# VectorE's order in the load stage of an adjacency network: low halves ahead of a scaling, one diagonal later, two scales taken over from GpSimd

## The chip, the cores and the metric

The kernel runs on one core of a Trainium2 chip. The metric is the device time of one execution in microseconds. The engines are TensorE (PE, with its weight loads listed as PEld), VectorE (DVE), ScalarE (ACT), GpSimd (POOL) and SyncE (SP), which issues the transfers of this kernel.

## What is computed

`x` is 2048x256, `adj` a symmetric-pattern 2048x2048 matrix in float32. Six graph layers are followed by a seventh of another kind:

```python
def gcn_layer(adj, x, w):
    return jax.nn.relu(adj @ (x @ w))

h = jnp.maximum(_layernorm(x), 0.0)
z = gcn_layer(adj, h, W1)      # 256 -> 128
z = gcn_layer(adj, z, W2)      # 128 -> 128
z = gcn_layer(adj, z, W3)      # 128 -> 64
z = gcn_layer(adj, z, W4)      # 64 -> 128
z = gcn_layer(adj, z, W5)      # 128 -> 128
z = gcn_layer(adj, z, W6)      # 128 -> 256
x = x + z
h = jnp.maximum(_layernorm(x), 0.0)
# adj_norm = D^-1/2 (adj + I) D^-1/2, D the row sums of adj + I
x = x + jax.nn.relu(adj_norm @ h @ W)
```

## The kernel before

**Storage.** The transposed adjacency matrix stays on the chip for all layers as two float16 halves, `at_hi` and `at_lo`, each 128 x 16 x 2048. Its 2048 rows are 16 blocks of 128 (NC = 16), and a block is a row piece of 128 x 2048. Blocks arrive in float32, 1 MB each, in `ring`, which has four slots; block c uses slot c % 4.

**The load stage** does layer 1 while the matrix comes in. For each block c the engines have these duties:

- SyncE (`load_columns`) issues the load of block c once `l1_mm` says that TensorE and `a_lo` says that VectorE are done with block c - 4. So the low halves of block c - 4 are the last to free a slot.
- ScalarE first takes `column_sums(c)` (line 373): absolute values into a bfloat16 scratch, and the sum of each row in `rowsum`. Its order is sums of c + 1, then `high_halves(c)` (line 380), which scales block c to float16 and needs `ascale` of block c. After the high halves of block 8 it copies the first two table rows out of PSUM (`tab_copy`, line 386), after those of block 13 the third, and after those of block 15 the fourth.
- The scale of a block (a power of two, from the row sum) is made by `column_scale(c)`. GpSimd has its own form of five small instructions (lines 321 to 325) and does blocks 0 to 13; VectorE has one of three (lines 610 to 613) and does blocks 14 and 15. Either raises `a_scale`, on which the high halves wait.
- VectorE does `low_halves(c)` (line 627, two inputs in SBUF and a scale): the block times its scale less the high half. Between them it does the layer normalization of the pieces of x (`ln_stats`, `centred`), copies transposed pieces of x out of PSUM (`hT_taken`), scales the products with W1 (`z1_scaled`, line 601, from PSUM), and makes `diagonals(g)` (line 635), which `tab_rows(g)` on TensorE spreads into a row of scales.
- TensorE multiplies each block in float32 (`columns`, later `last_columns`, line 1058): eight instructions for a block, two for each 128 x 512 product. It also transposes x (`transposes`), multiplies it by W1 (`first_z`, line 1052), and adds the absolute values over the rows in bfloat16 (`row_sums`, line 1081).

x is taken in six pieces; `z1_scaled(4)` is that of blocks 8 to 11 and `z1_scaled(5)` that of blocks 12 to 15. TensorE's `columns(8)` waits for the former (`z1_ready` 5), and the last four blocks wait for the latter (`z1_ready` 6).

**All orders are written out by hand.** Each engine runs its own list, and semaphores with constant counts join them. VectorE's list around the change is: low halves 5, `z1_scaled(4)`, low halves 6, `diagonals(1)`, low halves 7, statistics of piece 5, low halves 8, `hT_taken(5)`, low halves 9, `z1_scaled(5)`, low halves 10, `diagonals(2)`, low halves 11, 12, scale of 14, low halves 13. Then it takes the first result out of PSUM (`evacuate(1, 0, True)`, line 658), does the scale of 15, `diagonals(3)`, the maxima and the bounds of layer 2, and low halves 14 and 15 between further results.

TensorE's list from block 11 on is: `columns(11)`, row sums of 8 to 11, `tab_rows(2)`, the products of blocks 12 and 13 for the first two quarters of the result, row sums of 12 and 13, the products of 14 for these quarters, those of 15, quarter 2 of blocks 12 and 13, row sums of 14 and 15, `small_a(1, 0)` (line 1153: the first quarter times W2, which needs what `evacuate` wrote), and the remaining quarters with `small_a` between them. At `unit(2, ...)` layer 2 begins.

Of the kernel before, what the change touches and what calls it, by code (L numbers as in the profile page):

```python
# [46 lines left out]
def adjacency_net(nc, x, adj, adj_t, w1, w2, w3, w4, w5, w6, w7, out):  # L47
    N, D = x.shape
    NC = N // P
# [11 lines left out]
    with ExitStack() as ctx:  # L61
# [231 lines left out]
        @block.gpsimd  # L293
        def _(pool):
            nc.gpsimd.memset(half[:, :], -0.5).then_inc(consts, 1)
            nc.gpsimd.memset(ones[:, :], 1.0).then_inc(consts, 1)
            nc.gpsimd.memset(eye[:, :], 0.0).then_inc(pool_step, 1)
            pool.wait_ge(pool_step, 1)
            nc.gpsimd.affine_select(out=eye[:, :], in_=eye[:, :], compare_op=ALU.not_equal, fill=1.0, base=0,
                                    pattern=[[-1, P]], channel_multiplier=1).then_inc(consts, 1)  # L300
            nc.gpsimd.memset(mirror[:, :], MIRROR).then_inc(consts, 1)
            pool.wait_ge(consts, 4)
            pool_steps = [1]

            def pool_then(ins):

                pool_steps[0] += 1
                ins.then_inc(pool_step, 1)
                pool.wait_ge(pool_step, pool_steps[0])

            def deviations(p):

                a, b = pieces[p]
                pool.wait_ge(ln_var, p + 1)
                nc.gpsimd.tensor_tensor(rstd[:, a:b], var[:, a:b], half[:, a:b], ALU.pow).then_inc(ln_pow, 1)

            def column_scale(c):

                c = slice(c, c + 1)
                pool.wait_ge(abs_done, c.stop)  # L320
                nc.gpsimd.tensor_scalar(colz[:, c], rowsum[:, c], TINY, TO_HALF, ALU.max, ALU.mult)  # L321
                pool_then(nc.gpsimd.tensor_scalar(colk[:, c], rowsum[:, c], TINY, TO_HALF * ONE_BIT, ALU.max, ALU.mult))
                pool_then(nc.gpsimd.tensor_tensor(colz[:, c], colk[:, c], colz[:, c], ALU.subtract))
                pool_then(nc.gpsimd.tensor_tensor(ainv[:, c], colk[:, c], colz[:, c], ALU.subtract))
                nc.gpsimd.tensor_tensor(ascale[:, c].bitcast(I32), mirror[:, :], ainv[:, c].bitcast(I32),  # L325
                                        ALU.subtract).then_inc(a_scale, 1)

            deviations(0)
            deviations(1)
            for c in range(NC - 2):  # L330
                column_scale(c)
                if c in (0, 1, 5, 9):
                    deviations({0: 2, 1: 3, 5: 4, 9: 5}[c])
            pool_then(nc.gpsimd.partition_all_reduce(spare[:, 0:1], half[:, 0:1], P, RMAX))
            pool.wait_ge(red_done, 1)
            nc.gpsimd.partition_all_reduce(redm[:, 0:3], red[:, 0:3], P, RMAX).then_inc(redm_done, 1)
            for l in range(4):
                pool.wait_ge(zmax_done, l + 1)
                nc.gpsimd.partition_all_reduce(gmax[:, l + 2:l + 3], zmax[:, l + 2:l + 3], P,
                                               RMAX).then_inc(gmax_done, 1)  # L340
                if l == 0:
                    pool.wait_ge(wmax_done, 1)
                    nc.gpsimd.partition_all_reduce(wall[:, :], wmax[:, :], P, RMAX).then_inc(wmax_done, 1)
            pool.wait_ge(deg_sum, 1)
            nc.gpsimd.tensor_tensor(dcol[:, :], t16[:, :], half[:, :], ALU.pow).then_inc(deg_pow, 1)
            pool.wait_ge(zmax_done, 5)
            nc.gpsimd.partition_all_reduce(gmax[:, 6:8], zmax[:, 6:8], P, RMAX).then_inc(gmax_done, 1)
            nc.gpsimd.tensor_tensor(spare[:, :], half[:, 0:CG], half[:, 0:CG], ALU.mult).then_inc(pool_step, 1)
            pool.wait_ge(pool_step, pool_steps[0] + 1)
            nc.gpsimd.tensor_tensor(spare[:, :], spare[:, :], half[:, 0:CG], ALU.pow).then_inc(pool_step, 1)  # L350
            with pool.Fori(0, G) as g:
                pool.wait_ge(ln_var, g + (len(pieces) + 1))
                nc.gpsimd.tensor_tensor(rstd[:, bass.ds(g * CG, CG)], var[:, bass.ds(g * CG, CG)],
                                        half[:, 0:CG], ALU.pow).then_inc(ln_pow, 1)
# [188 lines left out]
        def _(dve):  # L543
            steps = [0]

            def step(ins):

                steps[0] += 1
                ins.then_inc(dve_step, 1)
                dve.wait_ge(dve_step, steps[0])  # L550
# [54 lines left out]
            def column_scale(c):  # L605

                c = slice(c, c + 1)
                dve.wait_ge(abs_done, c.stop)
                dve.wait_ge(a_scale, c.start)
                step(nc.vector.tensor_scalar(colz[:, c], rowsum[:, c], TINY, TO_HALF, ALU.max, ALU.mult))  # L610
                step(nc.vector.tensor_scalar(ainv[:, c].bitcast(I32), colz[:, c].bitcast(I32), EXPONENT, None,
                                             ALU.bitwise_and))
                nc.vector.reciprocal(ascale[:, c], ainv[:, c]).then_inc(a_scale, 1)

            def hT_taken(p):

                a, b = pieces[p]
                dve.wait_ge(hT_mm, p + 1)
                nc.vector.tensor_copy(hT[:, a:b, :], work01[:, 0:(b - a) * D].rearrange(
                    "p (c f) -> p c f", c=b - a)).then_inc(hT_done, 1)  # L620

            def low_halves(c):

                dve.wait_ge(a_hi, c + 1)
                if c >= CG:
                    dve.wait_ge(r_mm, c // CG if c < NC - 2 else 5)
                nc.vector.scalar_tensor_tensor(out=at_lo[:, c, :], in0=ring[:, c % CG, :], scalar=ascale[:, c:c + 1],  # L627
                                               in1=at_hi[:, c, :], op0=ALU.mult, op1=ALU.subtract).then_inc(a_lo, 1)
# [137 lines left out]
            for c in range(NC - 2):  # L766
                if c == 5:
                    diagonals(0)
                    hT_taken(4)
                if c == 7:  # L770
                    diagonals(1)
                if c == 9:
                    hT_taken(5)
                if c == 11:
                    diagonals(2)
                if c == 2:
                    weight_norms()
                if c % 4 == 2 and c < 12:
                    z1_scaled(c // 4 + 3)
                low_halves(c)  # L780
                if c in (3, 7):
                    ln_stats(c // 4 + 4)
                    centred(c // 4 + 4)
                if c == NC - 4:
                    column_scale(NC - 2)
            dve.wait_ge(tab_ready, 1)
            evacuate(1, 0, True)
            column_scale(NC - 1)
# [232 lines left out]
        def _(pe):  # L1021
# [54 lines left out]
            def row_sums(cs):  # L1076

                for c in cs:
                    pe.wait_ge(abs_done, c + 1)
                    for t in range(G):  # L1080
                        last = nc.tensor.matmul(work[32 * t:32 * t + 32, 2, :], onesb[:, 0:32],
                                                abs_of(c)[:, t * IT:(t + 1) * IT], start=c == 0, stop=c == NC - 1)
                last.then_inc(r_mm, 1)

            def tab_rows(g):

                pe.wait_ge(diag_ready, g + 1)
                pe.wait_ge(hT_done, 5 if g < 2 else 6)
                if g == 3:
                    pe.wait_ge(tab_ready, 2)  # L1090
                nc.tensor.matmul(work[:, TAB_BANK[g], :], onesb[:, :], diag[:, g % 2, :], start=True,
                                 stop=True).then_inc(tab_mm, 1)
# [153 lines left out]
            first_z(5)  # L1246
            columns(11)
            row_sums(range(8, 12))
            tab_rows(2)

            def last_columns(its, cs):

                for c in cs:
                    pe.wait_ge(row_in[c % CG], 16 * (c // CG) + 16)
                for it in its:
                    for c in cs:
                        done = first_product(c, it)
                    if cs[-1] == NC - 1:
                        done.then_inc(acc_done, 1)

            pe.wait_ge(z1_ready, 6)
            last_columns((0, 1), (12, 13))
            row_sums((12, 13))
            last_columns((0, 1), (14,))
            last_columns((0, 1), (15,))
            last_columns((2,), (12, 13))
# [112 lines left out]
```

## Time and profile before

| | us |
|---|---|
| median of 3 runs | 372.87 (372.35 to 373.74) |
| the profiled execution, its own time | 372.86 |
| its span in the trace | 371.0 |
| PE busy | 363.6 (98% of the span) |
| DVE busy | 167.8 (45%) |
| ACT busy | 158.2 (43%) |
| POOL busy | 47.2 (13%) |
| granted TensorE clock, mean | 0.998 of full speed |

The load stage is the first 84.6 us of the span. A row of a timeline gives the start of a piece of work, its time, the engine, the line of the kernel, the operation, the output and the inputs, and in square brackets how long the engine had been idle before it and what ended that. The time of a TensorE piece has a modelled end: the distance from one start to the next tells more than the time itself.

### The profile page before, as it was taken

The page shows a single profiled execution, that of the slowest core. Times are in us where ns is not written, and L with a number is a line of the kernel's source. Part 1 is how long each engine was busy: PE and PEld are TensorE (multiplying, and loading weights), DVE is VectorE, ACT ScalarE, POOL GpSimd, SP SyncE. Part 2 cuts the span into 40 slices and gives each one's busy share as a digit, 9 for nine tenths or more (in the row PEclk, how much of TensorE's full clock was granted, in tenths as well). Part 3 has the DMA queues.
Part 4 walks back from the last instruction along what each step waited for, and adds up shares of the span by engine and source line. Part 5 has one row for each costly group of instructions (what it writes and reads, how often), then busy time and mean ns, then how long its engine had stood idle before and what let it go on. Part 6 is the DMA issues. An engine that isn't in the chain of part 4 may idle for free.

```text
span 371.0 us, 5071 instructions
## 1 busy us (share of the span) xinstructions
PE 363.6 (98%) x1894; PEld 183.4 (49%) x1896; DVE 167.8 (45%) x374; ACT 158.2 (43%) x197; POOL 47.2 (13%) x100
## 2 busy tenths in 40 slices
PE   7999999999999999999999999999999999999995
PEld 7554545355444444444544444554555555544552
DVE  3688988599523154554351531345562320311112
ACT  2899889871334565545600000132325420411301
POOL 2445764310000000000003001011100000000000
PEclk9999999999999999999999999999999999999999
DMA  7996675513266546435000000000000010010101
GB/s 236 384 318 249 226 241 217 223 30 119 108 226 228 208 187 230 178 112 219 2 0 0 0 0 3 0 2 0 1 0 2 0 58 0 23 35 0 58 0 57
DMA packets 10324, 38.77 MB, mean 104 GB/s; under 512 B 961, under 2 KB 6081, under 8 KB 6337
## 3 DMA queue, kind: packets, MB, share of 16 engines
q1 hardware_dynamic: 10304, 38.51, 28.8%
q8 instruction: 13, 0.21, 0.2%
q14 instruction: 7, 0.05, 0.0%
HBM read 36.41 MB, written 2.10 MB: 104 GB/s over the span
## 4 chain that ended last, share of the span: by engine, by line
PE 82%; ACT 5%; DVE 4%; issue 3%; POOL 3%; DMA 3%; POOLq 0%; DVEq 0%; ACTq 0%; SPq 0%
PE acc L1110 19%; PE acc L1112 19%; PE acc L1111 19%; PE acc L1136 8%; PE acc L1141 4%; PE acc L1058 3%; DMA ring<-in_adj_t 3%; ACT at_hi L380 2%; DVE at_lo L627 2%; ACT at_lo L373 2%; PE work L1025 1%; POOL colz L321 1%; PE acc L1153 1%; PE work L1314 1%; PE work L1160 1%
## 5 line engine op out<-in xcount | busy, mean ns | idle before, releaser
L1110 PE MATMUL acc<-at_lo,z_hi 128*128 128x512 f16 (+1 forms) x256 | 97.0, 379 | 0.0
L1111 PE MATMUL acc<-at_hi,z_lo 128*128 128x512 f16 (+1 forms) x256 | 97.0, 379 | 0.0
L1112 PE MATMUL acc<-at_hi,z_hi 128*128 128x512 f16 (+1 forms) x256 | 97.0, 379 | 0.0
L627 DVE SCALAR_TENSOR_TENSOR at_lo<-ring,ascale,at_hi 128x2048 f16<-128x2048 f32 x16 | 37.5, 2346 | 6.2 <-ACT at_hi L380 6.1
L1112 PEld LDWEIGHTS acc<-at_hi,z_hi 128*128 128x128 f16 x256 | 25.0, 98 | 30.2
L1110 PEld LDWEIGHTS acc<-at_lo,z_hi 128*128 128x128 f16 x256 | 25.1, 98 | 27.9 <-issue 0.4
L1111 PEld LDWEIGHTS acc<-at_hi,z_lo 128*128 128x128 f16 x256 | 25.0, 98 | 27.6
L380 ACT ACTIVATE at_hi<-ring,ascale 128x2048 f16<-128x2048 f32 x16 | 31.8, 1992 | 2.6 <-POOL ascale L325 2.6
L1136 PE MATMUL acc<-at_hi,z_hi 128*128 128x512 f16 x128 | 31.2, 380 | 0.0
L1058 PE MATMUL acc<-ring,z_lo 128*128 128x512 f32 x64 | 29.4, 597 | 1.1 <-DMA ring<-in_adj_t 0.9
L429 ACT ACTIVATE ring<-ring 128x2048 f32<-128x2048 f32 x16 | 30.4, 1901 | 0.0
L1058 PE MATMUL acc<-ring,z_hi 128*128 128x512 f32 x64 | 29.0, 598 | 0.2 <-DVE z_hi L601 0.2
L373 ACT ACTIVATE at_lo<-ring 128x2048 bf16<-128x2048 f32 x14 | 26.6, 1901 | 2.6 <-DMA ring<-in_adj_t 2.5
L1110 PE MATMUL acc<-at_lo,ring 128*128 128x512 f16 x64 | 24.3, 379 | 0.0
L1111 PE MATMUL acc<-at_hi,ring 128*128 128x512 f16 x64 | 24.3, 379 | 0.0
L1112 PE MATMUL acc<-at_hi,ring 128*128 128x512 f16 x64 | 24.3, 379 | 0.0
L658 DVE SCALAR_TENSOR_TENSOR zT<-acc,tabrow 128x512 f32<-128x512 f32 x12 | 8.3, 689 | 31.5 <-PE acc L1112 31.0
L1136 PEld LDWEIGHTS acc<-at_hi,z_hi 128*128 128x128 f16 x128 | 11.3, 98 | 15.4 <-issue 4.3
L422 ACT ACTIVATE z_hi<-work,mm 128x512 f32 x4 | 2.7, 687 | 36.8 <-PE work L1195 36.8
L1058 PEld LDWEIGHTS acc<-ring,z_lo 128*128 128x128 f32 x64 | 11.6, 190 | 13.6 <-issue 11.3
L1058 PEld LDWEIGHTS acc<-ring,z_hi 128*128 128x128 f32 x64 | 11.6, 190 | 13.0 <-issue 13.0
L486 ACT ACTIVATE ring<-xs,nbias,rstd 128x256 f32<-128x256 f32 x16 | 8.3, 589 | 20.4 <-DVE nbias L969 20.4
(234 smaller groups left out, 437.5 us busy)
## 6 DMA issues: line engine op xcount, KB each, us to landing
ring<-in_adj SPq DMA_DIRECT2D x16, 1024.0 KB, 4.8
ring<-in_adj_t SPq DMA_DIRECT2D x15, 1024.0 KB, 4.8
xs<-in_x SPq DMA_DIRECT2D x3, 512.0 KB, 10.7
out<-xs SPq DMA_DIRECT2D x3, 512.0 KB, 3.0
ring<-in_adj_t SPq DMA_DIRECT2D x2, 512.0 KB, 5.7
xs<-in_x SPq DMA_DIRECT2D x2, 256.0 KB, 4.8
w7s<-in_L_gnn_W SPq DMA_DIRECT2D x1, 256.0 KB, 3.5
out<-xs SPq DMA_DIRECT2D x1, 256.0 KB, 2.2
```

Source lines behind the costliest of these rows:

```text
L373: nc.scalar.activation(abs_of(c), ring[:, c % CG, :], ACT.Abs, accum_out=rowsum[:, c:c + 1]).then_inc(abs_done, 1)
L380: nc.scalar.activation(at_hi[:, c, :], ring[:, c % CG, :], ACT.Copy, scale=ascale[:, c:c + 1]).then_inc(a_hi, 1)
L429: nc.scalar.activation(again[b % 2], again[b % 2], ACT.Copy, accum_out=degree[:, b:b + 1]).then_inc(deg_row, 1)
L486: return nc.scalar.activation(dst, xs[:, k:k + 1, :], ACT.Relu, scale=r[:, k:k + 1], bias=n[:, k:k + 1])
L627: nc.vector.scalar_tensor_tensor(out=at_lo[:, c, :], in0=ring[:, c % CG, :], scalar=ascale[:, c:c + 1], in1=at_hi[:, c, :], op0=ALU.mult, ...
L658: ins = nc.vector.scalar_tensor_tensor(out=d, in0=src, scalar=0.0, in1=t, op0=ALU.max, op1=ALU.mult)
L1058: return nc.tensor.matmul(acc[:, it * IT:(it + 1) * IT], z1_of(c), ring[:, c % CG, it * IT:(it + 1) * IT], start=c == 0, stop=c == NC - 1)
L1110: nc.tensor.matmul(out_, zh, b, start=first, stop=False)
L1111: nc.tensor.matmul(out_, zl, a, start=False, stop=False)
L1112: return nc.tensor.matmul(out_, zh, a, start=False, stop=last)
L1136: nc.tensor.matmul(out_, z_hi[:, (l - 1) % 2, j, :], at_hi[:, j, i], start=j == 0, stop=False)
L1141: done = nc.tensor.matmul(out_[half, :], z_hi[:, (l - 1) % 2, j, 0:Q], at_lo[:, j, i], start=False, stop=j >= NC - 2)
```

## The change

In VectorE's list of the load stage the low halves of blocks 6 and 10 now come ahead of `z1_scaled(4)` and `z1_scaled(5)`; the order at block 2 stays. `diagonals(2)` moves from behind low halves 10 to behind low halves 11. The scales of blocks 12 and 13 go from GpSimd to VectorE, which does that of block 12 behind `z1_scaled` at block 10, and that of 13 behind low halves 11; that of 14 stays behind low halves 12. On TensorE `tab_rows(2)`, which needs the third diagonals, moves from ahead of the products of blocks 12 and 13 to behind the row sums of these blocks.

```diff
@@ GpSimd
             deviations(1)
-            for c in range(NC - 2):
+            for c in range(NC - 4):
                 column_scale(c)
@@ VectorE
                 if c == 9:
                     hT_taken(5)
-                if c == 11:
+                if c == 12:
                     diagonals(2)
                 if c == 2:
                     weight_norms()
-                if c % 4 == 2 and c < 12:
+                if c == 2:
+                    z1_scaled(3)
+                low_halves(c)
+                if c in (6, 10):
                     z1_scaled(c // 4 + 3)
-                low_halves(c)
                 if c in (3, 7):
                     ln_stats(c // 4 + 4)
                     centred(c // 4 + 4)
-                if c == NC - 4:
-                    column_scale(NC - 2)
+                if c >= NC - 6 and c < NC - 3:
+                    column_scale(c + 2)
@@ TensorE
             row_sums(range(8, 12))
-            tab_rows(2)
...
             last_columns((0, 1), (12, 13))
             row_sums((12, 13))
+            tab_rows(2)
             last_columns((0, 1), (14,))
```

## Rows read from the trace of the kernel before

**Rows 1.** The waits of PE, 20 to 84.5 us: total us, times, longest.
```profile
PE acc L1058 <- DMA ring<-in_adj_t: 0.9, 1, 0.9
PE acc L1153 <- DVE zT L658: 0.2, 1, 0.2
```

**Rows 2.** The waits of PE, 84 to 371 us, same columns.
```profile
PE acc L1331 <- DVE zT L996: 0.6, 1, 0.6
```

**Rows 3.** The timeline of PE, 46 to 77 us.
```profile
46.68 3.70 PE L1058 MATMUL acc<-ring,z_lo 128*128 128x512 f32 x8
...
64.91 3.60 PE L1058 MATMUL acc<-ring,z_lo 128*128 128x512 f32 x8 [0.16 <-issue]
68.44 0.40 PE L1081 MATMUL work<-z_hi,onesb 128*32 128x512 bf16 x4
...
68.98 1.98 PE L1058 MATMUL acc<-ring,z_lo 128*128 128x512 f32 x4
71.86 3.70 PE L1058 MATMUL acc<-ring,z_lo 128*128 128x512 f32 x8 [0.89 <-DMA ring<-in_adj_t]
...
76.44 1.16 PE L1153 MATMUL acc<-wts,zT 128*128 128x128 f32 x8 [0.22 <-DVE zT L658]
```

**Rows 4.** The timeline of ACT, 49 to 70 us.
```profile
49.38 2.00 ACT L380 ACTIVATE at_hi<-ring,ascale 128x2048 f16<-128x2048 f32 x1 [1.01 <-POOL ascale L325]
51.29 1.06 ACT L386 ACTIVATE tabrow<-work 128x512 bf16<-128x512 f32 x2
52.25 1.91 ACT L373 ACTIVATE at_lo<-ring 128x2048 bf16<-128x2048 f32 x1
...
61.71 1.99 ACT L380 ACTIVATE at_hi<-ring,ascale 128x2048 f16<-128x2048 f32 x1
64.04 1.91 ACT L373 ACTIVATE z_lo<-ring 128x2048 bf16<-128x2048 f32 x1 [0.34 <-DMA ring<-in_adj_t]
...
67.61 2.00 ACT L380 ACTIVATE at_hi<-ring,ascale 128x2048 f16<-128x2048 f32 x1 [1.57 <-POOL ascale L325]
```

**Rows 5.** The timeline of DVE, 42 to 76 us.
```profile
42.45 1.13 DVE L601 TENSOR_SCALAR z_lo<-work,rstd 128x128 f32<-128x128 f32 x4 [0.81 <-PE work L1052]
43.49 2.34 DVE L627 SCALAR_TENSOR_TENSOR at_lo<-ring,ascale,at_hi 128x2048 f16<-128x2048 f32 x1
...
56.30 2.34 DVE L627 SCALAR_TENSOR_TENSOR at_lo<-ring,ascale,at_hi 128x2048 f16<-128x2048 f32 x1
60.45 1.13 DVE L601 TENSOR_SCALAR z_lo<-work,rstd 128x128 f32<-128x128 f32 x4 [1.81 <-PE work L1052]
...
64.35 2.35 DVE L627 SCALAR_TENSOR_TENSOR at_lo<-ring,ascale,at_hi 128x2048 f16<-128x2048 f32 x1
...
71.91 0.14 DVE L610 TENSOR_SCALAR colz<-rowsum 128x1 f32<-128x1 f32 x1
...
...
73.43 2.35 DVE L627 SCALAR_TENSOR_TENSOR at_lo<-ring,ascale,at_hi 128x2048 f16<-128x2048 f32 x1 [0.99 <-ACT at_hi L380]
```

**Rows 6.** The timeline of POOL, 42 to 65 us.
```profile
42.60 0.19 POOL L325 TENSOR_TENSOR ascale<-mirror,ainv 128x1 int32<-128x1 int32 x1
44.58 1.32 POOL L321 TENSOR_SCALAR colz<-rowsum 128x1 f32<-128x1 f32 x1 [1.79 <-ACT at_lo L373]
...
46.59 2.23 POOL L323 TENSOR_TENSOR colz<-colk,colz 128x1 f32<-128x1 f32 x1
...
59.34 0.19 POOL L324 TENSOR_TENSOR ainv<-colk,colz 128x1 f32<-128x1 f32 x1
...
61.90 2.61 POOL L321 TENSOR_SCALAR colz<-rowsum 128x1 f32<-128x1 f32 x1 [2.10 <-ACT z_hi L373]
```

**Rows 7.** Line 258's one DMA issue in 65 to 68 us, and its landing.
```profile
L258 SPq DMA_DIRECT2D ring<-in_adj_t x1: 327/327/327, 66.8 to 66.8; - x1
DMA to landing us min/median/max: 5.0/5.0/5.0
```

**Rows 8.** The landings of all 15 issues of line 258.
```profile
DMA to landing us min/median/max: 4.6/4.8/11.8
```

## The prediction

> **What bounds the kernel now.** I read the page first: PE is busy for 98% of the span at full clock. A change in the order of VectorE can then pay only where PE stands idle, so the next view is PE's waits. The reader is to see how few there are: in the load stage 0.9 us for a block of the matrix and 0.2 us for the first result [rows 1], and in the 286 us behind it one wait of 0.6 us at the very end [rows 2]. Everything behind the load stage is paced by PE and only shifts with it. So the gain has a ceiling, and it lies between 64.9 and 76.4 us.
>
> PE's timeline gives that ceiling. The same work is done twice there: eight float32 instructions and the row sums of two blocks. The first time it takes 68.98 - 64.91 = 4.07 us from start to start; the second time, from the arrival of block 15 to `small_a(1, 0)`, it takes 76.44 - 71.86 = 4.58 us [rows 3]. So 0.51 us are lost behind block 15 (the row sums of 15 wait for ScalarE, the first result for VectorE). Ahead of it the four instructions of block 14 start at 68.98. Eight take 68.44 - 64.91 = 3.53 us, so four take 1.76, and block 15 could begin at 70.74, but begins at 71.86 [rows 3]: 1.12 us lost to the transfer. Ceiling: 0.51 + 1.12 = **1.63 us**, 0.44% of 372.86.
>
> **Why block 15 is late.** Its load is issued at 66.8 and lands 5.0 us later [rows 7]. It is issued when low halves 11 end, which start at 64.35 [rows 5]. These wait for nothing of their own: VectorE comes to them late, from `z1_scaled(5)` at 60.45, for which it had idled 1.81 us, low halves 10, and the third diagonals [rows 5]. ScalarE's high halves of 11 start at 61.71 [rows 4] and end at 63.70, the earliest moment for low halves 11. The other loss starts with the high halves of block 12: ScalarE waits 1.57 us for GpSimd's scale, until 67.61 [rows 4]. GpSimd's first instruction for it starts at 61.90 and takes 2.61 us, where an unhindered one takes 0.19 [rows 6]: it stands for as long as VectorE's low halves run. The same shows at block 8: started at 44.58, one instruction of 2.23 us, and ScalarE waits 1.01 us until 49.38 [rows 4, 6].
>
> **Block 6 moved.** Low halves 6 no longer stand behind `z1_scaled(4)`, for which VectorE idled 0.81 us [rows 5]. They begin when low halves 5 end, near 41.6 in place of 43.49; `z1_scaled(4)` (1.04 us from start to start [rows 5]) then runs from 43.9 to 44.9. Who waits for it is `columns(8)` on PE, which starts at 46.68 [rows 3], so it costs nothing; the cover is 1.8 us. What it brings: GpSimd, which starts the scale of block 8 at 44.58 [rows 6], finds no low halves in its way until 46.4. The scalings from PSUM do not hold GpSimd: its instruction at 42.60 took 0.19 us beside the scaling that started at 42.45 [rows 5, 6]. Five instructions at some 0.27 us from start to start, with at most 0.6 us beside `diagonals(1)`, end before 46.5. ScalarE's high halves of 8 then start at 48.3 and not at 49.38. Not all of this 1.1 us survives: the table copies behind them must wait for PE's `tab_rows`, which end near 50.8, so the copies end near 51.5, and the sums of block 10 start there and not at 52.25 [rows 4]. **ScalarE is 0.7 us earlier from here**, on blocks that are in time already. High halves 10 stand three ScalarE instructions of 1.9 us behind the start of these sums: they begin at 57.25 in place of 57.95 and end at 59.24. Block 10's load goes out 2 us earlier too; nobody waits for it.
>
> **Block 10 moved.** Low halves 10 start at 59.27 instead of behind the scaling. They free block 14's slot near 61.6 in place of 63.8. `z1_scaled(5)` follows until 62.65; PE asks for it at 64.7 (64.91 [rows 3] less the 0.22 us of `tab_rows(2)`), cover 2 us. But here the move meets GpSimd. Its scale of block 11 has its fourth instruction at 59.34 [rows 6] (it cannot be earlier, as low halves 9 hold GpSimd from 56.30 to 58.6 [rows 5]). Now the low halves have started 0.07 us before it. By the instructions of 2.23 and 2.61 us [rows 6] it stands until 61.6, and the fifth ends near 61.9. High halves 11 then start at 61.9, not at the 61.03 that ScalarE's earlier order would allow: against the 61.71 of before [rows 4] that is no gain at all. So low halves 11 start when these end, at 63.9 in place of 64.35: **0.45 us earlier**.
>
> The Trainium skill, SBUF — State Buffer, "Who interferes with whom", has it that a VectorE instruction with two SBUF inputs and a GpSimd instruction that reads SBUF exclude each other for a whole instruction, and that the one issued first wins. The 2.23 and 2.61 us agree. By that rule the sum is the 1.1 us below; if the two only shared the port it would be the ceiling.
>
> **Scales of 12 and 13.** Each is three small VectorE instructions. The first of such three takes 0.14 us [rows 5]; with some 0.05 between them I take 0.55 us for all, and 1 us as the upper end. That of 12 runs from 62.7 to 63.2, in the time in which VectorE would wait for high halves 11: free. That of 13 runs behind low halves 11, together with `diagonals(2)` (about 0.7 us) until 67.5 (estimates; the upper end is 67.9); low halves 12 need high halves 12, done at 67.9: free with a cover of 0.4 us. Moving the diagonals off the path of low halves 11 is part of the 0.45 us. What the scale of 12 brings is ScalarE's 1.57 us: high halves 12 follow the sums of 13 at 65.94 (64.04 plus 1.9; block 13's load is where it was, since low halves 9 are). So low halves 13 start at 71.75 in place of 73.43 [rows 5], `evacuate`, 0.7 us behind their 2.3, ends near 74.7, and the sums of 15, two instructions behind high halves 13, end near 74.1. Both are before PE needs them (71.2 plus 3.53, and the row sums behind). The 0.51 us are gone.
>
> **`tab_rows(2)` moved.** It is one instruction of 0.22 us, taken out ahead of 64.91 and put in ahead of 68.98; it now waits for diagonals ready at 67.5, asked for at 68.7. PE waits for block 15 afterwards in any case. Cost 0.
>
> **Sum.** Block 15: low halves 11 0.45 us earlier. The landing itself was 5.0 us [rows 7], with a median of 4.8 and a smallest of 4.6 [rows 8]; I take 4.8, so another 0.2. PE starts block 15 at 71.86 - 0.65 = 71.2, still 0.5 us after it could. Behind it 0.5 are saved. Total 0.65 + 0.5 = **1.15 us**: 372.86 - 1.15 = 371.7. The profiled execution is 0.01 us from the median of the runs, so the same figure stands for both. Forecast's own range: landings from 4.6 to 5.3 us, 371.5 to 372.2; the upper end is block 13's, whose sums start at 64.04 [rows 4], 5.4 us after low halves 9 ended at 58.64 [rows 5], where for block 15 the same distance is 5.2 (66.69 to 71.86).
>
> **Rivals.**
>
> 1. *GpSimd is not caught at block 11* (its fourth and fifth instructions get in first, or low halves 10 come 0.5 us later, which happens if block 8's scale is still caught). With high halves 11 at 61.03 and low halves 11 at 63.2 the loss to block 15 shrinks to nothing: the ceiling, 372.86 - 1.63 = 371.2. For it: the margin is 0.07 us out of steps good to 0.2. Against: any start of low halves 10 between 58.8 and 59.6 catches an instruction, and if they come later ScalarE has gained nothing either.
> 2. *Only the end gains.* The transfer lands as late as before (in 5.3 us, with GpSimd caught longer than by low halves 10 alone), and only the 0.5 us behind it are saved: 372.4. For it: nothing in rows 4 puts high halves 11 earlier than before.
> 3. *Slower: the catch moves up a block.* If ScalarE's sums of 10 come so late that GpSimd's scale of block 10 is unfinished at 56.30 when low halves 9 start [rows 5], it stands to 58.6 and ends near 60; the scale of 11 then ends only behind low halves 10 (60.9 to 63.2), high halves 11 run 63.5 to 65.5, and block 15's load goes out at 67.9, 1.1 us later than before. Less the 0.2 + 0.5 that are saved, that is +0.4: 373.3. It needs the sums of 10 to end after 55, where I have 53.5; each further us costs one.
> 4. *ScalarE and GpSimd keep their times, the change only shuffles idle time*: 372.9. The 1.57 us wait speaks against it; it ends with its cause.
>
> **How the numbers follow.** Forecast 0.46 (371.7), rival 1 0.22 (371.2), rival 2 0.17 (372.4), rival 3 0.06 (373.3), rival 4 0.05, other 0.04. Range 370.9 to 372.9: it takes in rivals 1 and 2 with 0.3 us for the scatter of the runs and leaves out rival 3. Half a per cent, 1.86 us, is about what a measurement of this kernel can tell from no change; the ceiling of 1.63 us lies inside it. So faster by more needs a loss that PE's waits don't show: 0.08. Slower by more needs rival 3 four times over: 0.03. Within: 0.89.
>
> **What would show it.** ACT's wait of 1.57 us for the scale of block 12 gone, high halves 12 near 65.9; GpSimd's fourth instruction of block 11 at 2.2 us; high halves 11 at 61.9 and low halves 11 at 63.9; block 15 on PE near 71.2 with a wait of some 0.3 to 0.5 us; `small_a(1, 0)` near 75.3, with no wait for `zT`; behind that a trace shifted by the same amount. Wrong would be a wait of PE for `z1_ready` or the diagonals, or a start of layer 2 that moves by another amount than `small_a(1, 0)`.

## The result, and the profile after

The changed kernel takes 371.56 us (median of 7, 371.02 to 372.04) against 372.80 us (median of 7, 372.35 to 373.74): ratio 0.9972, 95% interval 0.9959 to 0.9984. The medians differ by 1.24 us; the ratio by itself stands for 1.04 us and its interval for 0.6 to 1.5. That is faster, and by less than half a per cent. The profiled execution took 371.2 us with a span of 369.4. Line numbers on TensorE are two higher than before: line 1058 is now 1060, 1153 is 1155.

TensorE's waits after the change, 20 to 84 us (engine, line, releaser; total us, times, longest), to set beside [rows 1]:

```profile
PE acc L1060 <- DMA ring<-in_adj_t: 0.2, 1, 0.2
PE acc L1060 <- issue: 0.2, 1, 0.2
```

The wait for the first result is gone, the one for block 15 is down from 0.9 to 0.2 us. TensorE's timeline, beside [rows 3]:

```profile
46.08 3.70 PE L1060 MATMUL acc<-ring,z_lo 128*128 128x512 f32 x8
...
63.10 1.05 PE L1083 MATMUL work<-at_lo,onesb 128*32 128x512 bf16 x16
64.08 3.70 PE L1060 MATMUL acc<-ring,z_lo 128*128 128x512 f32 x8
...
68.48 1.88 PE L1060 MATMUL acc<-ring,z_lo 128*128 128x512 f32 x4 [0.16 <-issue]
70.59 3.70 PE L1060 MATMUL acc<-ring,z_lo 128*128 128x512 f32 x8 [0.22 <-DMA ring<-in_adj_t]
...
74.76 1.16 PE L1155 MATMUL acc<-wts,zT 128*128 128x128 f32 x8
```

The first line matters for reading the others. Block 8 starts at 46.08 where it started at 46.68: 0.60 us earlier, and so does every product back to block 0, which the change does not touch. TensorE's whole list lies 0.60 us earlier in this execution, and its times after the change need 0.60 added before they are set beside those of before. Then block 15 starts at 71.19 (71.86 before) and `small_a(1, 0)` at 75.36 (76.44). Layer 2 starts at 82.91, with the offset 83.51, where it was 84.59: **1.08 us** by the order of the work. From there to the end the trace has 286.49 us (286.41 before): nothing is gained or given back later.

The other engines are shifted by less. ScalarE's sums of block 8, which the change does not touch either, start 0.32 us earlier than before (the first row is the trace before, the second the trace after):

```profile
42.49 1.91 ACT L373 ACTIVATE at_lo<-ring 128x2048 bf16<-128x2048 f32 x1 [1.04 <-DMA ring<-in_adj_t]
42.17 1.91 ACT L373 ACTIVATE at_lo<-ring 128x2048 bf16<-128x2048 f32 x1 [1.00 <-DMA ring<-in_adj_t]
```

VectorE's low halves 5 start 0.29 us earlier (39.29 and 39.00). So 0.60 added to a time of these engines sets it against TensorE, which is what the gain is read from; against their own work before, about 0.3 is the right offset.

ScalarE after the change, beside [rows 4]:

```profile
44.53 2.00 ACT L380 ACTIVATE at_hi<-ring,ascale 128x2048 f16<-128x2048 f32 x1 [0.36 <-POOL ascale L325]
...
48.33 1.99 ACT L380 ACTIVATE at_hi<-ring,ascale 128x2048 f16<-128x2048 f32 x1
50.22 1.05 ACT L386 ACTIVATE tabrow<-work 128x512 bf16<-128x512 f32 x2
51.18 1.90 ACT L373 ACTIVATE at_lo<-ring 128x2048 bf16<-128x2048 f32 x1
...
61.32 2.00 ACT L380 ACTIVATE at_hi<-ring,ascale 128x2048 f16<-128x2048 f32 x1 [0.31 <-POOL ascale L325]
63.23 1.89 ACT L373 ACTIVATE z_lo<-ring 128x2048 bf16<-128x2048 f32 x1
...
65.12 1.99 ACT L380 ACTIVATE at_hi<-ring,ascale 128x2048 f16<-128x2048 f32 x1
```

ScalarE's waits of 1.01 us (block 8) and 1.57 us (block 12) are gone; 0.36 us for the scale of block 7 and 0.31 us for that of block 11 are new. GpSimd shows why, beside [rows 6]:

```profile
39.28 2.14 POOL L321 TENSOR_SCALAR colz<-rowsum 128x1 f32<-128x1 f32 x1
41.48 2.20 POOL L322 TENSOR_SCALAR colk<-rowsum 128x1 f32<-128x1 f32 x1
...
58.74 0.19 POOL L324 TENSOR_TENSOR ainv<-colk,colz 128x1 f32<-128x1 f32 x1
59.01 2.27 POOL L325 TENSOR_TENSOR ascale<-mirror,ainv 128x1 int32<-128x1 int32 x1
```

and VectorE, beside [rows 5]:

```profile
39.00 4.61 DVE L627 SCALAR_TENSOR_TENSOR at_lo<-ring,ascale,at_hi 128x2048 f16<-128x2048 f32 x2
43.52 1.12 DVE L601 TENSOR_SCALAR z_lo<-work,rstd 128x128 f32<-128x128 f32 x4
...
58.89 2.35 DVE L627 SCALAR_TENSOR_TENSOR at_lo<-ring,ascale,at_hi 128x2048 f16<-128x2048 f32 x1 [0.85 <-ACT at_hi L380]
61.16 1.12 DVE L601 TENSOR_SCALAR z_lo<-work,rstd 128x128 f32<-128x128 f32 x4
...
63.35 2.35 DVE L627 SCALAR_TENSOR_TENSOR at_lo<-ring,ascale,at_hi 128x2048 f16<-128x2048 f32 x1 [0.63 <-ACT at_hi L380]
```

Low halves 5 and 6 now run back to back (4.61 us), and GpSimd's first two instructions for block 7 stand behind one each. At block 11 low halves 10 start at 58.89, 0.12 us ahead of the scale's fifth instruction, which then takes 2.27 us.

### The profile page after: what moved, and what is told of

Read it like the earlier page. It is cut to its first block, busy times and chain, and to the rows that moved or that the text cites. A ratio compares the mean times of both kernels' runs of the same rounds, so it can differ in the third digit from the quotient of the medians.

```text
span 369.4 us, 5069 instructions
## 1 busy us (share of the span) xinstructions
PE 362.8 (98%) x1894; PEld 182.7 (49%) x1896; DVE 168.7 (46%) x380; ACT 158.2 (43%) x197; POOL 44.8 (12%) x90
## 4 chain that ended last, share of the span: by engine, by line
PE 83%; ACT 6%; DMA 3%; POOL 3%; DVE 2%; issue 2%; POOLq 0%; DVEq 0%; SPq 0%; ACTq 0%
PE acc L1112 19%; PE acc L1113 19%; PE acc L1114 19%; PE acc L1138 8%; PE acc L1060 4%; PE acc L1143 4%; ACT at_lo L373 3%; DMA ring<-in_adj_t 3%; ACT at_hi L380 3%; PE work L1027 1%; DVE at_lo L627 1%; PE acc L1155 1%; PE work L1316 1%; PE work L1163 1%; PE work L1164 1%
```

## The experiments

Since a median of this kernel scatters by half a microsecond and more, most of what follows is read from the stage in the trace. The first four expectations use the distance from block 4's first product to layer 2; it turned out to take in a stretch that depends on when the loads begin (shown below), so from then on the measure starts at TensorE's row sums of blocks 8 to 11, called **the stage** here. Both ends are in the timelines: before 63.70 and 84.59, after 63.10 and 82.91. The columns count from the start of these row sums, in us:

| kernel | row sums of 8 to 11 start at | low halves 11 | block 15 on PE | `small_a(1, 0)` | layer 2 (the stage) | timed ratio to before, 95% |
|---|---|---|---|---|---|---|
| before | 63.70 | 0.65 | 8.16 | 12.74 | 20.89 | |
| before, again | 63.22 | 0.64 | 7.96 | 12.44 | 20.59 | |
| after | 63.10 | 0.25 | 7.49 | 11.66 | 19.81 | 0.9972, 0.9959 to 0.9984 |
| after, again | 63.05 | 0.14 | 7.41 | 11.59 | 19.74 | |
| scales alone | 63.69 | 1.10 | 8.41 | 12.59 | 20.73 | 1.0007, 0.9994 to 1.0020 |
| block 10 alone | 63.76 | 0.35 | 7.62 | 11.80 | 19.94 | 0.9982, 0.9970 to 0.9995 |
| after, block 6 undone | 62.76 | 0.19 | 7.53 | 11.71 | 19.86 | 0.9985, 0.9973 to 0.9997 |
| after, scale 11 on VectorE | 62.97 | 0.08 | 7.27 | 11.45 | 19.59 | 0.9968, 0.9954 to 0.9982 |
| after, diagonals back | 63.05 | 0.09 | 7.39 | 11.56 | 19.71 | 0.9984, 0.9971 to 0.9998 |
| after, scaling late | 63.78 | 0.28 | | 13.92 | 22.07 | 1.0077, 1.0058 to 1.0097 |
| after, wait filled | 62.68 | -0.01 | | 11.17 | 19.32 | 0.9975, 0.9959 to 0.9991 |
| the same, again | 62.94 | 0.10 | | 11.17 | 19.31 | |
| before, wait filled | 63.60 | 0.65 | | 12.45 | 20.59 | 0.9995, 0.9986 to 1.0004 |

From layer 2 to the end each of these traces has 286.4 to 286.5 us. The timed ratios of the versions with one part undone (0.9985, 0.9984) lie 0.0012 or so above that of after, half a microsecond, at the edge of its interval (0.9959 to 0.9984). The times alone neither show such a loss nor exclude it; where a part is called worth nothing below, that is said of the stage in the trace. Two traces of the same kernel differ in the stage by 0.30 us (before), 0.07 (after) and 0.01 (filled), so a difference of one or two tenths between single traces says little.

### The scales of 12 and 13 alone

```diff
 # on the kernel before
-            for c in range(NC - 2):
+            for c in range(NC - 4):
                 column_scale(c)
...
-                if c == NC - 4:
-                    column_scale(NC - 2)
+                if c >= NC - 6 and c < NC - 3:
+                    column_scale(c + 2)
```

> The kernel before with one part of the change: the scales of blocks 12 and 13 on VectorE, everything else in the old order. Measure: from the first product of block 4 on TensorE to the first instruction of layer 2, which was 55.48 us before (29.11 to 84.59) and 54.41 us after the change. Theory (the gain has two halves, an earlier low half of block 11 and the end of ScalarE's wait): ScalarE's wait of 1.57 us for the scale of block 12 is gone, but the new scale of block 12 stands ahead of low halves 11 and puts them 0.5 us later, so block 15 comes 0.5 us later while 0.5 us behind it are saved. Measure 55.4 to 55.6, time as before, 372.8. Rival (ending ScalarE's wait is the gain): measure 54.4, time 371.6.

Measured: 55.33 us (29.09 to 84.42), 0.07 under the range given; median 372.74 against 372.43, ratio 1.0007. ScalarE's waits from 60 to 83 us hold none for GpSimd any more:

```profile
ACT z_hi L422 <- PE acc L1153: 1.4, 1, 1.4
ACT at_lo L373 <- DMA ring<-in_adj_t: 0.9, 1, 0.9
ACT tabrow L386 <- PE work L1091: 0.6, 1, 0.6
```

ScalarE's largest wait for another engine ended, and the time did not move. Low halves 11 start 0.45 us later (1.10 in place of 0.65) and block 15 0.25 later, while 0.40 are saved behind it (4.18 in place of 4.58 to `small_a(1, 0)`). What is left, 0.16 us of the stage, is less than the two traces of before differ by. The rival falls: ending the wait is not the gain by itself.

### The order at block 10 alone

```diff
 # on the kernel before
-                if c % 4 == 2 and c < 12:
+                if c in (2, 6):
                     z1_scaled(c // 4 + 3)
                 low_halves(c)
+                if c == 10:
+                    z1_scaled(c // 4 + 3)
```

> The kernel before with one part of the change: low halves 10 ahead of the scaling of W1's products for blocks 12 to 15; scales stay on GpSimd. Theory: low halves 10 run 59.9 to 62.2, just behind GpSimd's scale of block 11, which is not caught; the scaling ends at 63.3, the diagonals at 63.95, and low halves 11 start there, 0.4 us earlier than 64.35. GpSimd's scale of block 12 starts at 61.9, is held only to 62.2, and is ready near 63.4, so ScalarE's wait of 1.57 us goes too, without moving the scale. Measure 54.4 to 54.7 (before 55.48, after 54.41), time 371.6 to 371.9. Rival (the scales on VectorE are needed): the wait stays above 1 us and the measure at 55.0 or more, time 372.3 or more.

Measured: 54.54 us (29.16 to 83.70), as the theory has it; median 371.82 against 372.43. ScalarE's wait for block 12 is gone here too, with GpSimd still making the scale. GpSimd's five instructions for it, with VectorE's work of the same time under them, show what holds it and what does not:

```profile
62.15 0.48 POOL L321 TENSOR_SCALAR colz<-rowsum 128x1 f32<-128x1 f32 x1 [2.21 <-ACT z_hi L373]
62.69 0.21 POOL L322 TENSOR_SCALAR colk<-rowsum 128x1 f32<-128x1 f32 x1
62.99 0.19 POOL L323 TENSOR_TENSOR colz<-colk,colz 128x1 f32<-128x1 f32 x1
63.26 0.19 POOL L324 TENSOR_TENSOR ainv<-colk,colz 128x1 f32<-128x1 f32 x1
63.53 0.71 POOL L325 TENSOR_TENSOR ascale<-mirror,ainv 128x1 int32<-128x1 int32 x1
```

```profile
60.21 2.35 DVE L627 SCALAR_TENSOR_TENSOR at_lo<-ring,ascale,at_hi 128x2048 f16<-128x2048 f32 x1 [1.43 <-ACT at_hi L380]
62.48 1.12 DVE L601 TENSOR_SCALAR z_lo<-work,rstd 128x128 f32<-128x128 f32 x4
63.51 0.68 DVE L635 TENSOR_TENSOR w7s<-eyeb,ainv 128x512 bf16<-128x512 bf16 x1
64.11 2.35 DVE L627 SCALAR_TENSOR_TENSOR at_lo<-ring,ascale,at_hi 128x2048 f16<-128x2048 f32 x1
```

The first stands until the low halves end, the next three run at their usual 0.2 us beside the scaling from PSUM, and the fifth, begun 0.02 us after the diagonals, takes 0.71 us in place of 0.19. This one exchange of two lines holds 0.95 of the 1.08 us (19.94 against 20.89; 0.65 against the second trace of before). Here the diagonals still stand ahead of low halves 11, which start with their end at 64.11.

### The order at block 6 undone

```diff
 # on the kernel after
-                if c == 2:
-                    z1_scaled(3)
+                if c in (2, 6):
+                    z1_scaled(c // 4 + 3)
                 low_halves(c)
-                if c in (6, 10):
+                if c == 10:
                     z1_scaled(c // 4 + 3)
```

> The changed kernel with the order at block 6 put back (scaling first, low halves 6 second). Theory: ScalarE waits again 1.0 us for the scale of block 8 and is 0.5 to 0.7 us later up to block 10, but low halves 10 then start just behind GpSimd's scale of block 11, which is no longer caught (its fifth instruction 0.19 us in place of 2.27), so high halves 11 and all behind stand where they do after the change. Measure 54.3 to 54.6 (after 54.41), time as after, 371.6 within 0.3. Rival (the move at block 6 carries a part of the gain): measure 54.9 or more, time 372.1 or more.

Measured: 54.63 us (27.99 to 82.62), 0.03 over the range given, median 371.95 against 372.43; the stage 19.86 (19.81 after). The theory holds. The median is 0.05 us over its range, and the rival's 372.1 lies 0.15 above it, so the times alone do not part the two; the stage in the trace does. ScalarE waits 0.52 us for the scale of block 8 instead of the 1.0 expected; GpSimd's fifth instruction for block 11 is not caught, since low halves 10 begin at 59.17, behind it:

```profile
58.44 0.19 POOL L324 TENSOR_TENSOR ainv<-colk,colz 128x1 f32<-128x1 f32 x1
58.70 0.19 POOL L325 TENSOR_TENSOR ascale<-mirror,ainv 128x1 int32<-128x1 int32 x1
```

So the move at block 6 is worth nothing in the trace: what it gives to ScalarE, the catch at block 11 takes.

### The scale of block 11 on VectorE as well

```diff
 # on the kernel after
-            for c in range(NC - 4):
+            for c in range(NC - 5):
                 column_scale(c)
...
-                if c >= NC - 6 and c < NC - 3:
+                if c >= NC - 7 and c < NC - 3:
                     column_scale(c + 2)
```

> The changed kernel with the scale of block 11 on VectorE as well, behind low halves 9. Theory (VectorE's low halves hold GpSimd's instruction for their whole length, and that costs high halves 11 0.31 us of wait and some more): no instruction of GpSimd is left to be caught, high halves 11 start 0.4 us earlier (in the coordinates of the changed kernel 60.9 in place of 61.32), low halves 11 follow, block 15 lands when TensorE is just ready for it. Measure 54.0 to 54.1 (after 54.41), time 371.2. Rival (the landing of block 15 does not follow low halves 11, or the next wait takes the place): measure 54.3 or more, time 371.5.

Measured: 54.54 us (28.02 to 82.56), median 371.41 against 372.43. By the number asked for, the expectation missed by 0.45 us, and the measure lies where the rival had it (54.3 or more). Part of that is the measure. This execution began its products 0.5 us earlier than the one it is compared with, ran into VectorE's centring ahead of the transposes of piece 4 (35.29 us), and lost 0.29 us there: from block 4's first product to these transposes it took 7.27 us (28.02 to 35.29), after the change 6.98 (28.50 to 35.48). The weight loads' waits from 26 to 76 us have the line for it (0.3 us after the change):

```profile
PEld work L1040 <- DVE z_hi L591: 1.0, 1, 1.0
```

The stage, which does not contain this, is 19.59, 0.22 us under that of after, where 0.4 were expected. That is more than the two traces of after differ by, and less than those of before do. High halves 11 start 1.94 us ahead of the row sums of blocks 8 to 11 (1.78 after), and low halves 11 0.17 us earlier than after. What is next is again a load: ScalarE's sums of block 12 start when the block lands. The mechanism shows, as far as one trace can tell, at half its price; the timed ratio (0.9968) cannot be told from that of after (0.9972).

### The third diagonals and their table row put back

```diff
 # on the kernel after
-                if c == 12:
+                if c == 11:
                     diagonals(2)
...
             row_sums(range(8, 12))
+            tab_rows(2)
...
             row_sums((12, 13))
-            tab_rows(2)
```

> The changed kernel with the third diagonals ahead of low halves 11 and their table row ahead of the products of blocks 12 and 13, as before. From here on the measure starts at TensorE's row sums of blocks 8 to 11, since the start of the stage scatters by a microsecond between executions: 20.89 us from there to layer 2's first instruction before (63.70 to 84.59), 19.81 after (63.10 to 82.91). Theory: the diagonals (0.6 us) fall into VectorE's wait of 0.63 us for high halves 11, and the table row's 0.22 us into TensorE's wait for block 15, so the move of both is worth nothing: 19.8 to 19.9, time as after. Rival (it is what puts low halves 11 earlier): low halves 11 0.5 us later, 20.3 or more.

Measured: the stage 19.71 (19.81 after); median 371.61 against 372.56. The diagonals run from 62.43, and low halves 11 start at 63.14, 0.09 us behind the row sums (0.25 after). The stage is 0.09 us under the range given and far from the rival's 20.3. The theory holds: with the rest of the change in place, this part is worth nothing.

### The scaling for blocks 12 to 15 too late

```diff
 # on the kernel after
-                if c in (6, 10):
+                if c in (6, 11):
                     z1_scaled(c // 4 + 3)
```

> The changed kernel with the scaling for blocks 12 to 15 behind low halves 11 in place of low halves 10, to see where the cover of that scaling ends. Theory: TensorE wants it 0.98 us after the row sums of blocks 8 to 11 begin (64.08 in the trace after the change), it ends near 66.7, so TensorE waits 2.6 us there for VectorE and loses its 0.4 us wait for block 15: measure 21.8 to 22.1 (19.81 after the change), time 373.7, above that of before. Rival (block 15's landing and the ends of VectorE and ScalarE still set the end): below 20.9.

Measured: the stage 22.07, and TensorE's waits have a new first line:

```profile
PE acc L1060 <- DVE z_lo L601: 2.7, 1, 2.7
```

The stage is the theory's (21.8 to 22.1): the cover of the moved scaling is real and ends where it was put. The time is not: 375.14 us (374.12 to 375.79, four runs), ratio 1.0077, where 373.7 was expected. The profiled span is 2.9 us over that of after, 2.26 of it the stage and 0.68 a later beginning of the row sums (63.78 against 63.10). The other three executions took 0.6 to 1.7 us more than this one, the fastest. Their mean granted TensorE clock was 0.995 of full speed, against 1.0 in the fastest; half a per cent of 372 us is 1.9 us (an estimate), enough for that. What lowered the clock is open, as only the fastest was traced.

### TensorE's wait filled, after and before

```diff
 # on the kernel after, and on the kernel before
-            last_columns((0, 1), (15,))
             last_columns((2,), (12, 13))
+            last_columns((0, 1), (15,))
```

> The changed kernel with one exchange in TensorE's list: quarter 2 of blocks 12 and 13 (1.72 us) ahead of block 15's products for the first two quarters. Theory: the 0.39 us that TensorE still loses to block 15's landing go, and what is due next, VectorE's first result (ready at 73.87), is still in time for the first quarter times W2 near 74.4: measure 19.4 (19.81 after), time 371.2. Rival (the first result now comes later, as its quarter ends 1.7 us later on TensorE, and the wait moves there): 19.8 or more.

> The same exchange in TensorE's list, made in the kernel before. Theory (the end there is set twice, by block 15 and by VectorE's low halves 13, which wait for ScalarE and GpSimd's scale of block 12): TensorE's 1.12 us in front of block 15 only move to a wait for the first result, which VectorE has at 76.4 in any case: measure 20.8 to 20.9 (before 20.89), time as before. Rival (the transfer alone was the bound): 19.8, as after the change.

Measured on after: the stage 19.32 us, 0.49 less, median 371.15 against 372.56, with `small_a(1, 0)` right behind the row sums. Twelve instructions now run in one row, where block 15 had stood apart:

```profile
68.06 5.31 PE L1060 MATMUL acc<-ring,z_lo 128*128 128x512 f32 x12 [0.16 <-issue]
73.31 0.61 PE L1083 MATMUL work<-at_lo,onesb 128*32 128x512 bf16 x8
73.85 1.16 PE L1155 MATMUL acc<-wts,zT 128*128 128x128 f32 x8
```

Measured on before: the stage 20.59, 0.2 us under the range given, but the same as the second trace of before; timed 0.9995. There the wait only moves, to ScalarE's sums of block 15 and VectorE's first result:

```profile
PE work L1081 <- ACT at_lo L373: 0.8, 1, 0.8
PE acc L1153 <- DVE zT L658: 0.2, 1, 0.2
```

Both theories hold in their mechanism. The kernel before had two bounds at nearly the same place, the transfer of block 15 and the chain of ScalarE and VectorE behind the scale of block 12; the change had to move both. The version with the filled wait has the shortest spans of all (368.4 and 368.7 us), and its ratio to before, 0.9975, does not separate it from after.

### Once more: where the stage begins

Three kernels were run again without an edit, to part the beginning of the stage from its length.

> The kernel before, unchanged, once more, to separate two things that a trace mixes: where the load stage begins, and how long it then takes. Theory (the order decides the stage, the arrival of the first loads decides its beginning): from the row sums of blocks 8 to 11 to layer 2 again 20.8 to 21.0 us (20.89 in the first trace) and from there to the end 286.4 (286.41), while the beginning of these row sums lies anywhere from 62.6 to 63.8 us (63.70). Rival (the beginning belongs to the kernel's order): the row sums at 63.6 to 63.8 again.

> The changed kernel, unchanged, once more. Theory (as for the kernel before): from the row sums of blocks 8 to 11 to layer 2 19.7 to 19.9 us (19.81), from there to the end 286.4, the row sums beginning anywhere from 62.6 to 63.8 (63.10). Rival (the change itself brings an earlier beginning): 62.7 to 63.1 again.

> The changed kernel with quarter 2 of blocks 12 and 13 ahead of block 15's products, once more. Theory: the same stage 19.3 to 19.4 us (19.32 in its first trace), whatever its beginning. Rival (its 0.5 us came from an early beginning): 19.6 or more with the row sums beginning later than 62.68.

Measured: before 20.59 us (0.2 under the expectation) with the row sums at 63.22 instead of 63.70; after 19.74 with 63.05; filled 19.31 with 62.94 instead of 62.68. Each order keeps its stage to 0.3 us or better while its beginning moves. The 63.22 of before speaks against its rival (63.6 to 63.8); the 63.05 of after decides nothing, as it fits the theory and the rival (62.7 to 63.1) alike. For before the 0.3 us are in front of and behind block 15 (8.16 and 7.96 us; 4.58 and 4.48). Between the two pairs of traces the change is worth 1.08 and 0.85 us; the medians say 1.24 and the ratio 1.04, with 0.6 to 1.5 in the interval.

## Why the prediction was right, and where a step was not

Step by step, with 0.60 us added to times of after:

- **The ceiling from TensorE's waits** held. 1.63 us was all there was in that trace; filled to the last (the filled version) it gives 1.57 (20.89 to 19.32). Between the second traces it is 1.28 (20.59 to 19.31).
- **Low halves 11 at 63.9**: 63.95. High halves 11 at 61.9: 61.92.
- **Block 15 at 71.2**: 71.19. Its landing took 4.8 us as assumed. Saved 0.67 where 0.65 were forecast.
- **0.5 us behind block 15**: 0.41 (4.58 to 4.17 us, 70.59 to 74.76). `small_a(1, 0)` at 75.36 where 75.3 was said, with no wait for the first result.
- **The sum**: 1.08 in the trace, 1.24 between the medians and 1.04 by the ratio, for 1.15.

An agreement to 0.1 us is in part luck. In the second trace of after low halves 11 start at 0.14 and not 0.25 behind the row sums. And the 0.2 us taken for a shorter landing are not the change's doing: block 15's load took 5.0 us in the first trace of before and 4.8 in the second, with the order unchanged.

Four steps missed, and none of them reached the sum.

1. "GpSimd, which starts the scale of block 8 at 44.58, finds no low halves in its way": true of block 8, but the step left out block 7, whose scale had been caught once (by low halves 5) and is now caught a second time by low halves 6. High halves 7 wait 0.36 us. The forecast of ScalarE was not hurt: by its own offset of 0.3 us the sums of 10 start at 51.5, as forecast, and about 0.75 earlier than the 52.25 of before (0.47 when set against TensorE, with 0.60 added).
2. GpSimd was to be caught at block 11 by the fourth instruction, and was by the fifth (2.27 us). The fourth stands at 59.34 as forecast. Low halves 10 were to start 0.07 us ahead of it and start at 59.49 when set against TensorE, at 59.2 by ScalarE's own offset (an estimate from the rows above). The two offsets differ by 0.3 us, more than the 0.27 from one instruction of GpSimd to the next. The scale was ready at the forecast 61.9 in either case.
3. "Moving the diagonals off the path of low halves 11 is part of the 0.45 us": with the diagonals put back the stage is 19.71. They fall into VectorE's wait for high halves 11. Of the 0.40 us by which low halves 11 start earlier, the exchange at block 10 alone brings 0.30 with the diagonals still ahead.
4. "What the scale of 12 brings is ScalarE's 1.57 us": the wait has two cures. The exchange at block 10 alone frees GpSimd in time, and the scale on VectorE alone ends the wait and gains next to nothing, because its 0.45 us stand ahead of low halves 11.

One reading was off too. GpSimd's 2.61 us at 61.90 were read as lasting for VectorE's low halves. These end near 63.8 (61.49 and 2.34 us); the instruction ends at 64.51, with the diagonals that follow them directly (63.75 and 0.69 us).

So one of the four parts carries most of the gain in the traces, and the forecast, which reckoned all four together, could not have told that. Of the rivals, the uncaught scale (ceiling, 371.2) was put to the test with the scale of 11 on VectorE: the stage shrinks by a further 0.22 us, not by 0.5, since the landing of block 12 is next. That only the end gains (rival 2) falls with block 15, 0.67 us earlier. The catch at block 10 (rival 3) did not come, as ScalarE's sums of 10 ended at 53.8, before the 55 that it needed. That only idle time moves (rival 4) falls with the measured gain.

## What to carry to other kernels

Where one engine is busy for 98% of the span, measure the ceiling first: find the same sequence of its instructions with and without the waits and subtract. Then look for the instruction that frees the buffer of the last load, and take everything off its engine's queue ahead of it that someone needs only later. It pays only where that engine does not wait there anyway, as the diagonals showed. The longest wait of another engine is not the place to look first: here, ending it alone gained next to nothing. When two bounds end within a few tenths of each other, filling one moves the wait to the other until both are moved.

## What the runs showed of the hardware

**VectorE's two-input instructions hold GpSimd's small ones.** In all thirteen traces an instruction of GpSimd (0.19 to 0.21 us alone) that begins 0.08 us or more behind the start of VectorE's low halves takes until they end: 2.14, 2.20 and 2.27 us after the change, 2.23 before. Where the diagonals follow the low halves directly it can take until these end too (2.61 us before). The diagonals alone (0.68 us, two inputs in SBUF) hold it for 0.71 us, and the scaling from PSUM not at all. The Trainium skill, SBUF — State Buffer, "Who interferes with whom", states this for VectorE instructions with two SBUF inputs, with the one issued first in front; the fifth instruction for block 11 (58.89 for VectorE against 59.01) agrees.

Unexpected was how little decides it. Low halves 10 begin 0.12 us ahead of the fifth instruction after the change and 0.47 us behind it (59.17 against 58.70) with block 6 undone, and there they catch no instruction of that scale. In both traces of the version with the wait filled they begin 0.01 and 0.03 us ahead of the fifth instruction, and it is not held. Here are VectorE and GpSimd in the first of these traces:

```profile
58.57 2.35 DVE L627 SCALAR_TENSOR_TENSOR at_lo<-ring,ascale,at_hi 128x2048 f16<-128x2048 f32 x1 [0.95 <-ACT at_hi L380]
58.58 0.19 POOL L325 TENSOR_TENSOR ascale<-mirror,ainv 128x1 int32<-128x1 int32 x1
```

So the starts in a trace do not tell which of two came first when they lie within some 0.05 us (with block 10 alone, an instruction begun 0.02 us behind the diagonals was held), and whether the scale of block 11 is caught can change between executions of versions that have the same order on both engines. That version's gain does not hang on it: TensorE comes to block 15 some 1.3 us later than after the change (an estimate: eight instructions of 0.43 us behind 68.06, which is 71.5, less 62.68, against 7.49), and the catch costs high halves 11 a wait of 0.31 us.

**The beginning of the stage scatters.** Block 0's first product starts at 8.74 us in the trace before, 8.13 after, 7.91 in the second trace of before, and anywhere from 7.55 to 8.80 in the thirteen traces, before anything that the change touches. That is as much as the whole change is worth, and two single traces can show it as a gain. Here it did: the spans differ by 1.6 us, the order of the work by 1.08. Whether the kernel has a part in it is open: four of the five traces with the kernel before as their base start at 8.64 or later, and seven of the eight with the changed kernel as theirs at 8.13 or earlier.
